# Eight gated rows summed by three VectorE instructions instead of eight, and all sums of half two placed in the first attention half

## The chip, the cores and the metric

The kernel runs on one core of a Trainium2 chip. The metric is the device time of one execution in microseconds (us). A core has five engines that run their own instruction streams and meet at semaphores: PE (TensorE, matrix products), DVE (VectorE), ACT (ScalarE), POOL (GpSimd, which here issues the indirect transfers) and SP (SyncE, which issues most other transfers).

## What is computed

Sixteen sequences of 256 tokens with 128 channels pass through two layers. The first layer is a mixture of 8 experts, a linear attention, and the same mixture again. The second layer, around which the change lies, is a mixture of 160 small experts with 8 chosen per token, a softmax attention, and the same mixture with the same weights again:

```python
x = x + 0.5 * _L1_ffn_ref(_layernorm(x), ...)
x = x + _L1_attn_ref(_layernorm(x), ...)
x = x + 0.5 * _L1_ffn_ref(_layernorm(x), ...)

# in _L1_ffn_ref
probs = sigmoid(x @ router_w.T + expert_bias)
top_w, top_idx = top_k(probs, 8)
top_w = top_w / (sum(top_w) + 1e-09) * 2.5
routed = sum over the 8 chosen experts e of top_w[e] * (silu(x @ w_gate[e].T) @ w_down[e].T)
return routed + shared
```

For every token the kernel must therefore add eight expert outputs of 128 channels, each multiplied by the token's gate for that expert.

## The kernel before

The 4096 tokens are 32 tiles of 128; `x` holds all of them in SBUF as fp32, one tile being 128 partitions by 128 channels. The 160-expert mixture runs on two halves of 16 tiles, and there are two such mixtures, so it runs four times; the code numbers these runs r = 0 to 3 (r = 0 and 1 are the two halves of the first mixture, r = 2 and 3 those of the second). Half one is tiles 0 to 15, half two tiles 16 to 31.

One run has these steps:

- `router1_*`: layer norm, router product, the top eight, and the place of each token's row in a table sorted by expert. `shared_*` adds the shared expert's output to `x`.
- `scatter_gpsimd`: POOL issues 128 indirect transfers (16 tiles by 8 experts) that write the normed tokens to their places in DRAM (`slots_in`).
- `groups_*`: 36 groups of 8 blocks are loaded, turned (line 914), multiplied by the expert's first matrix (926) and second one (938); DVE copies half of the turned tokens (1013), the weights (1020) and the results (1037), and SP stores the results in DRAM (`slots_out`). After every second group DVE does a piece of other work, the *aside*: in r = 0 and 2 the gates of a tile (`gates1_tile`, line 790), in r = 1 and 3 a tile's weighted sum of the other half (`combine`, r = 0 and 2).
- `gather_gpsimd`: POOL issues 128 indirect transfers (line 1063) that bring the eight expert rows of each token of a tile back into `yr`, a ring of three tiles. The gather of a tile waits until the tile three before it has been summed (semaphore `combined`).
- `combine` (lines 990 to 1005) is the weighted sum of one tile: DVE waits for the tile's eight transfers, then eight `scalar_tensor_tensor` (line 1000) each multiply a row of `yr` by its gate and add it to `x`, and `tile_stats` takes the sums for the next layer norm (line 360).

The engines' programs are written out by hand and every engine takes its own in order. Between the groups of r = 1 and those of r = 2, VectorE's order is

```python
groups_vector(c, M1, 1, lambda t: combine(c, M1, 0, t))
ln_stats_vector(c, 6, 0, HALF_TILES)
attn1_vector(c, A1, 0, lambda k: combine(c, M1, 1, k))
ln_stats_vector(c, 7, 0, HALF_TILES)
router1_vector(c, M1, 2)
shared_vector(dve, M1, 2)
for t in range(HALF_TILES // 2, HALF_TILES):
    combine(c, M1, 1, t)
ln_stats_vector(c, 8, HALF_TILES, TILES)
attn1_vector(c, A1, 1, lambda k: [gates1_tile(c, M1, 2, 2 * k + j) for j in range(2)])
```

The softmax attention `attn1_*` takes its sequences ("batches", eight per half); after each batch DVE calls `aside` with the batch's number 0 to 7. In the first half it sums there one tile of half two, tiles 0 to 7 of that half; the other eight come after the router and the shared expert of r = 2. The layer norm of the second attention half (`ln_stats_vector` number 8) needs all sixteen. In the second attention half the aside is the gates of two tiles of r = 2. POOL's program in this place is the gathers of r = 1 and then the scatters of r = 2, in one queue.

Of the kernel before, what the change touches and what calls it, by code (L numbers as in the profile page):

```python
# [14 lines left out]
ALU = mybir.AluOpType  # L15
ACT = mybir.ActivationFunctionType
AX = mybir.AxisListType.X
# [4 lines left out]
P = 128  # L22
BATCH, SEQ, D = 16, 256, 128
# [11 lines left out]
HALF_TILES = TILES // HALVES  # L35
TOP, EXPERTS, INTER = 8, 160, 64
# [103 lines left out]
def build(nc, a, out):  # L140
    with ExitStack() as ctx:
        def sb(name, shape, dt=F32):
            return ctx.enter_context(nc.sbuf_tensor(name, shape, dt))
# [8 lines left out]
        x = sb("x", [P, TILES, D])  # L152
# [43 lines left out]
        gate8 = sb("gate8", [P, HALVES, HALF_TILES * TOP])  # L196
# [8 lines left out]
        def region():  # L205
            inner = ExitStack()

            def within(name, shape, dt=F32):
                return inner.enter_context(nc.sbuf_tensor(name, shape, dt))
            return inner, within  # L210
# [30 lines left out]
        space, at = region()  # L241
# [14 lines left out]
        space, at = region()  # L256
# [9 lines left out]


        yr = sb("yr", [P, 3, TOP, D])
        space, at = region()
        with space:  # L270
            qk_parts1 = at("qk_parts1", [P, 2, 3, SEQ], BF16)
# [28 lines left out]
        def stage_sems(stage, names):  # L300
            return {n: sem(f"{stage}_{n}") for n in names.split()}
# [6 lines left out]
        A1 = stage_sems("attn1", "xn turned hb product weights qk first rest second third bounced stacked0 stacked1 k vp v scored top neg exp tp pt "  # L308
                                "weighed yT turned2 added vset")
        M1 = stage_sems("moe1", "normed turned tokens logits logit masked sigmoid ranked totalled placed rows "  # L310
                                "table tabled tablein0 tablein1 scattered0 scattered1 sup shidden sdown sadded "
                                "x0 x1 x2 x3 w0 w1 w2 w3 gturned gleft gright gup ghidden gdown gout stored0 stored1 stored2 "
                                "fetched0 fetched1 fetched2 uploaded wup combined")
# [42 lines left out]
        def tile_stats(t, count):  # L356

            issued[0] += count
            for j in range(count):
                nc.vector.bn_stats(bst[:, t + j, :], x[:, t + j, :]).then_inc(s_stats, 1)  # L360
# [18 lines left out]
        def ln0_vector(dve, stage):  # L379
            for q in range(QUADS):  # L380
                after(dve, M0["turned"], stage * QUADS + q - 1)
                for j in range(QUAD):
                    last = normalise(xn[:, q % 2, j:j + 1, :], q * QUAD + j)
                last.then_inc(M0["xn"], 1)
# [273 lines left out]
        def own_tiles(r):  # L658
            return (r % HALVES) * HALF_TILES
# [331 lines left out]
        def combine(c, s, r, t):  # L991

            dve = c.eng
            R = r * HALF_TILES + t
            half = r % HALVES
            dve.wait_ge(s[f"fetched{R % 3}"], 16 * TOP * (R // 3 + 1))
            xt = x[:, own_tiles(r) + t, :]
            for k in range(TOP):
                at = t * TOP + k
                ins = nc.vector.scalar_tensor_tensor(xt, yr[:, R % 3, k, :], gate8[:, half, at:at + 1], xt, ALU.mult, ALU.add)  # L1000
                if k < TOP - 1:
                    c.link(ins)
            ins.then_inc(s["combined"], 1)
            dve.wait_ge(s["combined"], R + 1)
            tile_stats(own_tiles(r) + t, 1)

# [843 lines left out]
        @block.vector  # L1850
        def _(dve):
            c = Chain(dve, s_dve)
            nc.vector.memset(fill[:], 0.0).then_inc(s_fill, 1)
            nc.vector.memset(all_ones[:], 1.0).then_inc(s_setup, 1)
            c.link(nc.vector.memset(ones_e[:], 1.0))
            dve.wait_ge(s_x, 16)
            with dve.Fori(0, TILES // 8) as i:
                tile_stats(i * 8, 8)
            issued[0] = TILES
            dve.wait_ge(s_const, CONSTS)  # L1860
            nc.vector.scalar_tensor_tensor(before_own[:], ident[:], TURNED - 1.0, causal[:, 0:P], ALU.mult, ALU.add)\
                .then_inc(s_setup, 1)

            ln_stats_vector(c, 1, 0, TILES)
            ln0_vector(dve, 0)
            router0_vector(c, 0)
            experts0_vector(dve, 0)
            experts0_vector(dve, 1)
            ln_stats_vector(c, 2, 0, TILES)
            attn0_vector(c, A0)  # L1870
            issued[0] = 3 * TILES
            ln_stats_vector(c, 3, 0, TILES)
            ln0_vector(dve, 1)
            router0_vector(c, 1)
            experts0_vector(dve, 2)
            ln_stats_vector(c, 4, 0, HALF_TILES)
            router1_vector(c, M1, 0)
            shared_vector(dve, M1, 0)
            experts0_vector(dve, 3)
            for t in range(HALF_TILES):  # L1880
                gates1_tile(c, M1, 0, t)
            gates1_sums(c, 0)
            ln_stats_vector(c, 5, HALF_TILES, TILES)
            router1_vector(c, M1, 1)
            shared_vector(dve, M1, 1)
            groups_vector(c, M1, 0, lambda t: gates1_tile(c, M1, 1, t))
            gates1_sums(c, 1)
            groups_vector(c, M1, 1, lambda t: combine(c, M1, 0, t))
            ln_stats_vector(c, 6, 0, HALF_TILES)
            attn1_vector(c, A1, 0, lambda k: combine(c, M1, 1, k))  # L1890
            ln_stats_vector(c, 7, 0, HALF_TILES)
            router1_vector(c, M1, 2)
            shared_vector(dve, M1, 2)
            for t in range(HALF_TILES // 2, HALF_TILES):
                combine(c, M1, 1, t)
            ln_stats_vector(c, 8, HALF_TILES, TILES)
            attn1_vector(c, A1, 1, lambda k: [gates1_tile(c, M1, 2, 2 * k + j) for j in range(2)])
            gates1_sums(c, 2)
            ln_stats_vector(c, 9, HALF_TILES, TILES)
            router1_vector(c, M1, 3)  # L1900
            shared_vector(dve, M1, 3)
            groups_vector(c, M1, 2, lambda t: gates1_tile(c, M1, 3, t))
            gates1_sums(c, 3)
            groups_vector(c, M1, 3, lambda t: combine(c, M1, 2, t))
            for t in range(HALF_TILES):
                combine(c, M1, 3, t)
# [83 lines left out]
```

## Time and profile before

| what | us |
|---|---|
| median of 3 runs (2590.78 to 2605.31) | 2595.66 |
| the profiled execution | 2597.86 |
| its span, first to last instruction | 2596.1 |
| VectorE busy (62%) | 1613.5 |
| TensorE busy (64%) | 1668.6 |
| GpSimd busy (44%) | 1130.4 |

The profiled execution takes 1.8 us more than its span. All moments below are in us from the start of that span. No engine is busy throughout; which one sets the time changes from stage to stage, and is read from the waits and the chain of work that ended last.

### The profile page before, as it was taken

The numbers are of one execution on the slowest core, as the hardware profiler recorded it, in microseconds if no ns is written. First come the engines' busy times: TensorE is split into PE (matmuls) and PEld (weight loads), VectorE is DVE, ScalarE is ACT, GpSimd is POOL, SyncE is SP. The second block draws the span as 40 slices with busy tenths as digits, with TensorE's granted clock in tenths as the row PEclk, the third lists the DMA queues.
The fourth block names the chain that finished last, engine by engine and source line by source line (L and its number), as shares of the span: only waits on it lengthen the run. The fifth ranks groups of instructions, "written<-read, shape, count | busy, mean of one in ns | idle before, by whom it ended". The sixth has DMA issues, their size and how long they took to land.

```text
span 2596.1 us, 44646 instructions
## 1 busy us (share of the span) xinstructions
PE 1668.6 (64%) x13030; PEld 1278.4 (49%) x13030; DVE 1613.5 (62%) x5376; ACT 878.9 (34%) x1805; POOL 1130.4 (44%) x1159
## 2 busy tenths in 40 slices
PE   3785788888885956357767757741666677677200
PEld 3563565566665645346656644430445566555200
DVE  5563455555544579847767766773777677677433
ACT  2673444444442726112222136620664222122000
POOL 1441000000001417777646633427771674566476
PEclk9897899999996978678877768775887788778655
DMA  9744667766640804469989853402433798899322
GB/s 341 205 114 82 111 112 121 121 110 108 118 89 5 203 19 134 133 206 323 298 256 297 279 143 88 79 15 64 123 113 94 237 323 269 277 281 279 104 61 56
DMA packets 364086, 414.81 MB, mean 160 GB/s; under 512 B 49700, under 2 KB 298600, under 8 KB 363880
## 3 DMA queue, kind: packets, MB, share of 16 engines
q1 hardware_dynamic: 281576, 323.85, 47.3%
q0 software_dynamic: 32768, 67.17, 8.8%
q10 hardware_dynamic: 49536, 21.38, 3.3%
q8 instruction: 88, 1.44, 0.2%
q14 instruction: 118, 0.97, 0.1%
HBM read 237.88 MB, written 174.33 MB: 159 GB/s over the span
## 4 chain that ended last, share of the span: by engine, by line
PE 27%; issue 25%; DVE 22%; POOL 13%; DMA 5%; ACT 3%; SPq 2%; DVEq 2%; ACTq 1%; POOLq 0%
POOL yr L1063 6%; POOL slots_in L1051 5%; PE bank L914 5%; PE bank L926 5%; DVE junk L790 4%; DVE x L1000 4%; PE bank L938 4%; DVE yg L1037 2%; DMA k_rows<-bounce 2%; DVE score L1020 2%; PE bank L1469 2%; DVEq L852 1%; DVE top L1658 1%; POOL qk_parts L1350 1%; SPq L1093 1%
## 5 line engine op out<-in xcount | busy, mean ns | idle before, releaser
L1063 POOL DMA_INDIRECT yr<-slots_out,row x512 | 485.1, 947 | 416.3 <-DVE x L1000 152.5
L1051 POOL DMA_INDIRECT slots_in<-xn_all,into x512 | 498.3, 973 | 281.9 <-issue 172.6
L914 PE MATMUL bank<-ident,xg 128*128 128x128 f32 x1152 | 201.0, 331 | 231.7 <-DVE half_T L1013 146.9
L914 PEld LDWEIGHTS bank<-ident,xg 128*128 128x128 f32 x1152 | 158.3, 168 | 254.6 <-issue 213.6
L1037 DVE COPY yg<-bank 128x512 f32<-128x512 f32 x288 | 184.4, 683 | 155.7 <-PE bank L938 139.4
L1000 DVE SCALAR_TENSOR_TENSOR x<-yr,gate,x 128x128 f32<-128x128 f32 x512 | 180.3, 352 | 161.7 <-DMA yr<-slots_out,row 145.8
L961 ACT ACTIVATE half_T<-bank 128x512 f32<-128x512 f32 x144 | 86.0, 597 | 549.9 <-PE bank L914 377.8
L1350 POOL TENSOR_TENSOR qk_parts<-qk_rest,qk_parts 128x512 bf16<-128x512 f32 x32 | 37.0, 1177 | 495.8 <-ACT qk_parts L1278 495.8
L1361 DVE SCALAR_TENSOR_TENSOR score<-score,causal 128x384 f32<-128x384 f32 x256 | 134.6, 567 | 184.2 <-ACT score L1263 184.1
L926 PE MATMUL bank<-half_T,score 128*64 128x128 f32 x2304 | 208.2, 339 | 0.0
L938 PE MATMUL bank<-wd,score 64*128 64x128 f32 x2304 | 186.7, 308 | 0.0
L926 PEld LDWEIGHTS bank<-half_T,score 128*64 128x64 f32 x2304 | 166.3, 173 | 33.9 <-issue 33.6
L938 PEld LDWEIGHTS bank<-wd,score 64*128 64x128 f32 x2304 | 159.1, 210 | 30.6 <-issue 30.6
L790 DVE SCALAR_TENSOR_TENSOR junk<-place,pick 128x160 f32<-128x160 f32 x512 | 161.8, 381 | 0.0
L1263 ACT ACTIVATE score<-bank 128x384 f32<-128x384 f32 x256 | 111.2, 488 | 117.5 <-PE bank L1116 117.5
L1020 DVE COPY score<-up_all 128x64 f32 x1152 | 139.8, 214 | 13.1 <-issue 12.9
L1136 PE MATMUL bank<-score,v 128*64 128x256 f32 (+1 forms) x1024 | 119.4, 357 | 31.3 <-DVE score L1361 22.5
L625 DVE SCALAR_TENSOR_TENSOR xn<-bank,spread 128x512 f32<-128x512 f32 x128 | 88.1, 691 | 81.1 <-DMA spread<-roots 39.9
L1569 ACT ACTIVATE prob<-bank,negtop 128x256 f32<-128x256 f32 x256 | 109.8, 495 | 83.3 <-DVE negtop L1661 83.3
L1658 DVE TENSOR_REDUCE top<-bank 128x2 f32<-128x512 f32 x128 | 88.0, 687 | 75.9 <-PE bank L1459 75.9
L1013 DVE COPY half_T<-bank 128x512 f32<-128x512 f32 x144 | 98.3, 683 | 54.0 <-PE bank L914 46.8
L1469 PE MATMUL bank<-ident,prob 128*128 128x128 f32 x512 | 99.9, 329 | 42.5 <-ACT prob L1569 41.0
(193 smaller groups left out, 3426.4 us busy)
## 6 DMA issues: line engine op xcount, KB each, us to landing
xg<-slots_in SPq DMA_DIRECT2D x144, 512.0 KB
slots_out<-yg SPq DMA_DIRECT2D x144, 512.0 KB
spread<-roots SPq DMA_DIRECT2D x32, 1024.0 KB, 8.8
slots_in<-fill SPq DMA_DIRECT2D x16, 1536.0 KB, 5.3
slots_in<-fill SPq DMA_DIRECT2D x6, 3072.0 KB, 26.6
wd<-in_moe_experts ACTq DMA_DIRECT2D x576, 32.0 KB
wd<-in_moe_experts SPq DMA_DIRECT2D x576, 32.0 KB
bounce<-qk_parts SPq DMA_DIRECT2D x32, 384.0 KB, 3.0
```

The lines of the kernel that those rows point to most:

```text
L790: c.add(nc.vector.scalar_tensor_tensor(junk1[:, k % 4, :], place1[:, t, :], place8[:, half, at:at + 1], pick1[:, t, :], ALU.is_equal, ALU. ...
L914: last = nc.tensor.transpose(bank[j // QUAD][:, (j % QUAD) * P:(j % QUAD + 1) * P], xg[:, G % 4, j * D:(j + 1) * D], ident[:])
L926: last = nc.tensor.matmul(bank[2 + G % 2][e * INTER:(e + 1) * INTER, (j // 2) * P:(j // 2 + 1) * P], wu[:, G % 3, j, :], xgT[:, G % 2, j * ...
L938: last = nc.tensor.matmul(bank[4 + 2 * (G % 2) + e][:, (j // 2) * P:(j // 2 + 1) * P], hidT[rows, G % 2, (j // 2) * P:(j // 2 + 1) * P], w ...
L1000: ins = nc.vector.scalar_tensor_tensor(xt, yr[:, R % 3, k, :], gate8[:, half, at:at + 1], xt, ALU.mult, ALU.add)
L1020: last = nc.vector.tensor_copy(wu[:, G % 3, tile, :], up_all[:, bass.ds(places[tile], INTER)])
L1037: nc.vector.tensor_copy(own[:, e], bank[4 + 2 * (G % 2) + e][:].rearrange("p (k d) -> p k d", d=D))\
L1051: nc.gpsimd.indirect_dma_start(slots_in, bass.IndirectOffsetOnAxis(into8[:, half, at:at + 1], 0), xn_all[:, own_tiles(r) + t, :], None).th ...
L1063: nc.gpsimd.indirect_dma_start(yr[:, R % 3, k, :], None, slots_out[half], bass.IndirectOffsetOnAxis(row8[:, half, at:at + 1], 0))\
L1136: nc.tensor.matmul(vals[p % 2][rows, cols], v0[:, own, jt, h * E0:(h + 1) * E0], w, start=(jt == 0), stop=(jt == 1))
L1361: nc.vector.scalar_tensor_tensor(w, w, 1.0, causal[:], ALU.add, ALU.mult).then_inc(s["masked"], 1)
L1469: last = nc.tensor.transpose(turns[h % 2][:, jt * SEQ + it * P:jt * SEQ + (it + 1) * P], prob[:, h % 4, it, jt * P:(jt + 1) * P], ident[:])
```

## The change

`combine` becomes three instructions: one product of the tile's 8 by 128 gathered values with their gates, in place in `yr` (the gate is repeated along the 128 channels), one `tensor_reduce` that adds the eight rows into a new tile `ysum`, reading `yr` with the expert index innermost, and one add into `x`. Each waits for the one before.

Second, in the first attention half the aside of batch k sums the tiles 2k-1 and 2k (batch 0 only tile 0), tile 15 follows behind the attention's last instruction, and the loop behind the shared expert goes.

```diff
+        ysum = sb("ysum", [P, 2, D])
...
-            xt = x[:, own_tiles(r) + t, :]
-            for k in range(TOP):
-                at = t * TOP + k
-                ins = nc.vector.scalar_tensor_tensor(xt, yr[:, R % 3, k, :], gate8[:, half, at:at + 1], xt, ALU.mult, ALU.add)
-                if k < TOP - 1:
-                    c.link(ins)
-            ins.then_inc(s["combined"], 1)
+            xt, rows = x[:, own_tiles(r) + t, :], yr[:, R % 3]
+            gates = gate8[:, half, t * TOP:(t + 1) * TOP].unsqueeze(2).broadcast_to([P, TOP, D])
+            c.link(nc.vector.tensor_tensor(rows, rows, gates, ALU.mult))
+            c.link(nc.vector.tensor_reduce(ysum[:, R % 2, :], rows.rearrange("p k d -> p d k"), AX, ALU.add))
+            nc.vector.tensor_tensor(xt, xt, ysum[:, R % 2, :], ALU.add).then_inc(s["combined"], 1)
...
-            attn1_vector(c, A1, 0, lambda k: combine(c, M1, 1, k))
+            attn1_vector(c, A1, 0, lambda k: [combine(c, M1, 1, t) for t in (2 * k - 1, 2 * k) if t >= 0])
+            combine(c, M1, 1, HALF_TILES - 1)
             ln_stats_vector(c, 7, 0, HALF_TILES)
             router1_vector(c, M1, 2)
             shared_vector(dve, M1, 2)
-            for t in range(HALF_TILES // 2, HALF_TILES):
-                combine(c, M1, 1, t)
```

VectorE at the end of the last batch of the first attention half, where `den`, `out` and `x` are the attention's own last steps. Before, one sum of eight instructions (the row with x8) stands there:

```order
L1661 TENSOR_SCALAR negtop<-top 128x2
L1000 SCALAR_TENSOR_TENSOR x<-yr,gate,x 128x128 x8
L360 BN_STATS bst<-x 128x6
L1676 RECIPROCAL den<-bank 128x16
L1679 TENSOR_TENSOR out<-bank,den 128x128 x2
L1685 TENSOR_TENSOR x<-out,x 128x256
```

With the change (its line numbers are those of the changed file, one or so off from before):

```order
L1660 TENSOR_SCALAR negtop<-top 128x2
L1000 TENSOR_TENSOR yr<-yr,gate 128x1024
L1001 TENSOR_REDUCE ysum<-yr 128x128
L1002 TENSOR_TENSOR x<-x,ysum 128x128
L361 BN_STATS bst<-x 128x6
L1000 TENSOR_TENSOR yr<-yr,gate 128x1024
L1001 TENSOR_REDUCE ysum<-yr 128x128
L1002 TENSOR_TENSOR x<-x,ysum 128x128
L361 BN_STATS bst<-x 128x6
L1675 RECIPROCAL den<-bank 128x16
```

Two sums, of three instructions each, now stand ahead of the attention's last steps; the reduce writes 128 values and reads 1024.

VectorE from the shared expert of r = 2 (the `x4` row that adds it to `x`) to the layer norm of the second attention half, before:

```order
L809 SCALAR_TENSOR_TENSOR x<-bank,x 128x512 x4
L1000 SCALAR_TENSOR_TENSOR x<-yr,gate,x 128x128 x8
L360 BN_STATS bst<-x 128x6
L1000 SCALAR_TENSOR_TENSOR x<-yr,gate,x 128x128 x8
L360 BN_STATS bst<-x 128x6
...
L1000 SCALAR_TENSOR_TENSOR x<-yr,gate,x 128x128 x8
L360 BN_STATS bst<-x 128x6
L341 TENSOR_TENSOR lnt<-bst 128x16
```

and with the change:

```order
L810 SCALAR_TENSOR_TENSOR x<-bank,x 128x512 x4
L342 TENSOR_TENSOR lnt<-bst 128x16
L343 TENSOR_TENSOR lnt<-bst 128x16
L344 TENSOR_TENSOR lnt<-bst 128x16
L345 TENSOR_SCALAR mean<-lnt 128x16
```

The eight sums between the two are gone from here. No instruction of another engine moves within its own program.

## Rows read from the trace of the kernel before

Columns: part 4 of the page gives shares of the span; a row of a group gives line, engine, operation, operands, count, then busy us, mean ns of one, and idle us before them with what ended it. A row of a window gives the stretch and its length, busy us (instructions) of PE, PEld, DVE, ACT and POOL, the granted TensorE clock as a share of full speed, DMA share and GB/s. A row of a timeline gives start, duration, engine, line and operation.

**Rows 1.** The page, parts 4 and 5: chain by engine, and the weighted sums

```profile
PE 27%; issue 25%; DVE 22%; POOL 13%; DMA 5%; ACT 3%; SPq 2%; DVEq 2%; ACTq 1%; POOLq 0%
L1000 DVE SCALAR_TENSOR_TENSOR x<-yr,gate,x 128x128 f32<-128x128 f32 x512 | 180.3, 352 | 161.7 <-DMA yr<-slots_out,row 145.8
```

**Rows 2.** The chain that ended last by line, 1346.26 to 1518 us

```profile
by line: DVE x L1000 24.0%; PE bank L914 16.4%; PE bank L926 15.2%; PE bank L938 12.4%; issue 10.6%; DVEq L852 6.9%; DVE score L1020 6.5%; DVE yg L1037 4.2%; DVE half_T L1013 2.5%; DVEq L1020 1.0%; DVE bst L360 0.3%; DVEq L125 0.0%
```

**Rows 3.** Windows over fifteen periods of each of the four grouped-expert stages

```profile
1157.80:1310.85 153.05, 117.50 (x1196) 98.95 (x1198) 117.63 (x564) 34.38 (x61) 100.03 (x104) 0.83 0.92 298
1346.26:1515.82 169.56, 122.21 (x1196) 103.52 (x1198) 127.02 (x458) 34.49 (x61) 101.91 (x108) 0.80 0.88 273
2054.67:2211.52 156.85, 117.96 (x1196) 100.33 (x1198) 118.58 (x565) 34.38 (x61) 96.72 (x101) 0.83 0.90 292
2248.52:2418.81 170.29, 121.43 (x1180) 103.02 (x1182) 127.04 (x458) 34.64 (x61) 99.86 (x106) 0.79 0.87 270
```

**Rows 4.** Timeline of DVE: one aside of the second grouped-expert stage

```profile
1346.26 3.05 DVE L1000 SCALAR_TENSOR_TENSOR x<-yr,gate,x 128x128 f32<-128x128 f32 x8
...
1349.56 0.67 DVE L1013 COPY half_T<-bank 128x512 f32<-128x512 f32 x1
```

**Rows 5.** Timeline of DVE between the shared expert and the second attention half

```profile
1741.68 3.05 DVE L1000 SCALAR_TENSOR_TENSOR x<-yr,gate,x 128x128 f32<-128x128 f32 x8
...
1796.65 3.06 DVE L1000 SCALAR_TENSOR_TENSOR x<-yr,gate,x 128x128 f32<-128x128 f32 x8 [6.48 <-DMA yr<-slots_out,row]
1799.75 0.29 DVE L360 BATCH_NORM_STATS2 bst<-x 128x6 f32<-128x128 f32 x1
1800.08 0.19 DVE L341 TENSOR_TENSOR lnt<-bst 128x16 f32<-128x16 f32 x1
```

**Rows 6.** Timeline of POOL: the last gather of half two, the first scatter

```profile
1794.01 0.94 POOL L1063 DMA_INDIRECT yr<-slots_out,row  x1 [0.30 <-issue]
1795.26 1.00 POOL L1051 DMA_INDIRECT slots_in<-xn_all,into  x1 [0.30 <-issue]
```

**Rows 7.** Windows over the batches of the two attention halves

```profile
1562.98:1693.88 130.90, 91.96 (x650) 62.06 (x650) 92.98 (x266) 85.59 (x207) 57.09 (x61) 0.80 0.39 84
1579.94:1659.94 80.00, 57.01 (x378) 39.63 (x377) 53.99 (x154) 50.70 (x124) 30.19 (x32) 0.77 0.39 87
1685.41:1693.88 8.47, 5.03 (x49) 2.67 (x48) 6.35 (x22) 4.41 (x9) 5.69 (x7) 0.89 0.18 47
1837.75:1966.72 128.97, 83.39 (x606) 58.38 (x610) 100.64 (x406) 81.23 (x199) 91.36 (x95) 0.83 0.36 104
1857.72:1937.77 80.05, 50.72 (x379) 36.14 (x377) 62.05 (x246) 50.63 (x124) 60.83 (x63) 0.85 0.38 112
1937.77:1966.72 28.95, 20.18 (x144) 13.44 (x146) 24.46 (x107) 18.14 (x44) 15.40 (x16) 0.77 0.28 79
```

**Rows 8.** Timeline of DVE: the gate sums of one batch of the second attention half

```profile
1917.42 0.39 DVE L790 SCALAR_TENSOR_TENSOR junk<-place,pick 128x160 f32<-128x160 f32 x1
...
1922.44 0.59 DVE L368 TENSOR_SCALAR xn<-x,mean,rstd 128x128 f32<-128x128 f32 x2
```

**Rows 9.** DVE groups by line and shape: prices of the new operations

```profile
L1692 DVE TENSOR_TENSOR qk_rest<-qk_T,qk_parts 128x512 f32<-128x512 f32 x16 | 11.1, 695 | 17.2 <-ACT qk_parts L1595 13.6 <-ACT qk_T L1597 3.6
L801 DVE TENSOR_TENSOR gate<-gate,gsum 128x128 f32<-128x128 f32 x4 | 1.2, 291 | 0.1
L431 DVE TENSOR_REDUCE wsum<-gate 128x32 f32<-128x256 f32 x2 | 0.8, 420 | 0.1
L342 DVE TENSOR_TENSOR lnt<-bst 128x16 f32<-128x16 f32 x6 | 1.1, 178 | 0.0
L342 DVE TENSOR_TENSOR lnt<-bst 128x32 f32<-128x32 f32 x3 | 0.6, 208 | 0.0
L352 DVE TENSOR_TENSOR lnt<-lnt,var 128x16 f32<-128x16 f32 x6 | 1.0, 174 | 0.2
L352 DVE TENSOR_TENSOR lnt<-lnt,var 128x32 f32<-128x32 f32 x3 | 0.6, 192 | 0.1
```

## The prediction

> **What bounds the kernel now.** I read the chain of waits first, then, stage by stage, the windows and VectorE's timeline. No engine bounds the whole: the chain that ended last is 27% TensorE, 22% VectorE, 13% GpSimd and 25% issue [rows 1]. So each edit is priced in its own stage, at four places.
>
> In the grouped-expert stages with sums (r = 1 and 3) the chain runs through the weighted sums: 24.0% of it, its largest part, although VectorE is also idle there [rows 2]. DVE does the sum between two of its own steps for the next groups, and TensorE waits for those. A window over fifteen periods of two groups takes 153.05 and 156.85 us where the aside is a tile's gates (r = 0, 2), 169.56 and 170.29 where it is a tile's sum (r = 1, 3) [rows 3]: 1.10 and 0.90 more per period. The sum's aside lasts 3.30 us, 1346.26 to 1349.56 [rows 4]; two gate asides last 5.02, so one 2.51 [rows 8]. 0.79 us more of aside cost 1.10 and 0.90 us of period: a microsecond on this aside costs 1.39 or 1.13 us, in the mean 1.26.
>
> Between the shared expert of r = 2 and the second attention half lie 58.4 us, 1741.68 to 1800.08, in which VectorE sums eight tiles and mostly waits for their rows (the last one waited 6.48 us) [rows 5]. GpSimd sets that pace, one transfer each 0.94 + 0.30 = 1.24 us, 9.92 per tile, and the rows of a tile lie ready 2.64 us after its last issue starts (1794.01 to 1796.65) [rows 5, 6].
>
> In the attention halves the two engines alternate. The same four batches take 80.00 us in the first half, with an aside of 3.30, and 80.05 in the second, with 5.02 [rows 7, 8]: there the longer aside came with a granted clock of 0.85 in place of 0.77, which cancels it. So the work of a batch outside its aside is 16.7 us in one and 15.0 in the other.
>
> The tail, 16 sums behind the last group, is paced by the same gathers (9.92 us a tile against 3.30 of summing); only its last sum counts.
>
> **The price of the new sum.** The old one takes 3.10 us, 1796.65 to 1799.75, of which 0.04 is the step to the next instruction, plus 0.20 to the end of the aside [rows 4, 5]. For the new one no row has the size, so I extend rows.
>
> - Product, 1024 elements: 192 ns at 32 elements and 695 at 512 give 1.048 ns per element [rows 9], so 0.695 + 512 x 1.048 = 1.23 us. That one operand repeats an element costs nothing: 128 elements with a repeated operand took 291 ns [rows 9], on the same line.
> - Last add, 128 elements: 0.29 us [rows 9].
> - Three steps between instructions: 0.12 us.
> - The reduce, 1024 elements read: the dear unknown. The near row reads 256 neighbouring elements in 420 ns [rows 9]. At 1.048 ns the rest makes 1.23 us: the lower end. But here each element lies 512 bytes from the one read before it (128 fp32). The trace has one line that skips: line 342 reads one of six fp32 values per tile, 24 bytes apart. From 16 to 32 elements it grows from 178 to 208 ns, 1.88 ns per element, and line 352, the same operation on neighbours, from 174 to 192, 1.13 [rows 9]. So the skipping read runs at not much over half speed. I take 2.0 ns, between 1.88 and twice the plain rate, 2.10, as the first 16 elements hide part of it: 0.152 fixed (420 less 256 x 1.048) + 1024 x 2.0 = 2.20 us. Upper end: three plain steps, 3.14 ns, 3.37 us.
>
> The Trainium skill has a rule on either side. "SBUF — State Buffer", Specifications (TRN2), says that SBUF is read in lines of 16 bytes, with at least two reads per line wanted for full bandwidth and a penalty for each new line; line 342 agrees, and by that rule the reduce is the dear one. "VectorE: DVE Perf Modes", Mode 1× (REGULAR), has one result per cycle and counts odd strides among what works there; by it I estimate (1024 + 151) / 0.96 = 1.22 us, and the sum below would be that of rival B.
>
> The new sum is then 1.23 + 2.20 + 0.29 + 0.12 = 3.84 us, its aside 4.04: **0.74 us longer** than before, though it has five instructions fewer.
>
> **The change part by part**
>
> - *The 58.4 us go.* All sixteen sums stand ahead; the second half's layer norm follows the shared expert at once. The scatters of r = 2 keep their place: before they began 4.8 us ahead of that layer norm (1795.26) [rows 5, 6], held by the gathers; now they are held by the places that DVE computes, and the second half runs beside them as before. **-58.4**.
> - *The first attention half grows.* From the first aside to the last one the second half took 128.97 us with seven asides of 5.02, so 93.83 without [rows 7, 8]. With one aside of one sum and six of two: 4.04 + 6 x 8.08 + 93.83 = 146.35. Behind it come the last double aside, 8.08, the attention's closing steps, 8.47 - 3.30 = 5.17 [rows 4, 7], and tile 15, 4.04. Together 163.64 against 130.90 [rows 7]: **+32.7**. In its favour I take the second half's 15.0 us outside the aside, as a longer gap stood there too; with the first half's 16.7 four batches add 6.8.
> - *Do the gathers keep up?* Two tiles take 19.8 us, a batch 8.08 + 15.0 = 23. At the short end: tiles 12 to 15 may go from the first sum of batch 5 on; rows of tile 15 are there 3.84 + 39.7 - 1.24 + 2.64 = 44.9 us after that batch's aside begins. DVE comes to it after 28.95 - 10.04 + 16.16 [rows 7, 8], then 8.08 and 5.17: 48.3 us. No wait.
> - *The sums in r = 1 and 3.* 32 asides, 0.74 longer, by 1.26: **+29.8** (26.8 to 32.9 by the two factors).
> - *The tail.* One last sum: **+0.7**. The other 15 hide behind the gathers, 9.92 a tile; without that cover they would cost 11.
>
> Sum: -58.4 + 32.7 + 29.8 + 0.7 = +4.8. The profiled execution took 2597.86 us, 2.2 above the median of the runs, so 2602.7 on its own scale and **2600** as a median. What the move gives, the dearer sum takes back. At 1.88 ns it is 7.4 lower (0.13 us on 16 asides, on 32 x 1.26, and on one), at 2.10 5.7 higher; with the factors and the clock this case's own range is 2589 to 2614.
>
> **The rivals**
>
> *B, the reduce reads at the plain rate.* The sum takes 2.87, its aside 3.07, 0.23 less than before. First half: 3.07 + 6 x 6.14 + 93.83, then 6.14 + 5.17, a wait of 1.5 for tile 15 (by the same count rows at 43.9, DVE at 42.5), and 3.07: 149.6, so +18.7. Stages r = 1 and 3: -9.3. Tail -0.2. With -58.4: -49.2, 2546. For it: one single stream is read, where line 342 reads two, and that line has few elements. Against it: the 1.88.
>
> *C, the skipping read is dearer still*, on the other side: 512 bytes may meet what 24 bytes do not. At the upper end the sum takes 5.01, the aside 5.21, +1.91. First half +51.5, stages +77.0, tail +1.9, less 58.4: +72, 2668. It decides from a reduce of about 2.34 us on (each 0.1 us costs 5.7, and 8.2 are missing to +13). For it: no row skips so far. Against it: no row shows a skip that costs more than 1.88 ns.
>
> *D, the change doesn't do what it says*: the first half's sums wait for GpSimd and the 58.4 us only move there. Against it: 23 us a batch and 19.8 of gathering. Its price, the 1.5 us of B or a few more, lies within A.
>
> **How the numbers follow.** A measurement tells about 0.5%, 13 us, from no change. A (the sum above): 0.63, of which 0.04 below -13 and 0.11 above +13. B: 0.27, all faster. C: 0.10, all slower. Faster 0.31, same 0.48, slower 0.21. The range reaches from B to the upper end of A, 2546 to 2614; it leaves out C and half of B's lower side, about 0.2.
>
> **What would show it.** Right: a reduce of 2.1 to 2.3 us and a product of 1.2; periods in r = 1 and 3 some 0.9 us longer; 160 to 167 us from the first aside of the first half to its layer norm; that of the second half within a microsecond of the shared expert. Wrong: a reduce near 1.2 (B) or above 2.34 (C); DVE idle on transfers inside the first half (D); batches that keep the 16.7 us.

## The result, and the profile after

| kernel | median, us | lowest to highest | runs |
|---|---|---|---|
| before | 2595.99 | 2583.12 to 2605.31 | 12 |
| with the change | 2582.39 | 2577.70 to 2589.24 | 12 |

The medians differ by 13.6 us. The ratio is 0.9953, with a 95% interval of 0.9936 to 0.9969: the change makes the kernel faster by about half a per cent, right at the bound that the prediction drew for "no change". The forecast was 2600, 17.6 us too slow and on the other side of the time before. The 2582 lies inside the wide range, but below the 2589 to 2614 that the likeliest case was given.

The profiled execution took 2578.59 us with a span of 2576.8 (before: 2597.86 and 2596.1). First the groups of VectorE by line and shape: the three instructions of the new sum. A row gives count, busy us and mean ns of one.

```profile
L1000 DVE TENSOR_TENSOR yr<-yr,gate 128x1024 f32<-128x1024 f32 x64 | 78.3, 1224 | 109.4 <-DMA yr<-slots_out,row 109.4
L1001 DVE TENSOR_REDUCE ysum<-yr 128x128 f32<-128x1024 f32 x64 | 120.4, 1882 | 2.2
L1002 DVE TENSOR_TENSOR x<-x,ysum 128x128 f32<-128x128 f32 x64 | 18.7, 292 | 2.2
```

The product (1224) and the add (292) are as forecast (1230 and 290). The reduce takes 1882 ns where the prediction put 2200. That is the number on which everything below turns.

Windows of the changed kernel: the fifteen periods of r = 1 and of r = 3, the first attention half, and the batches of the second, cut as in [rows 3, 7].

```profile
1346.65:1525.17 178.52, 125.45 (x1196) 107.25 (x1194) 135.88 (x383) 34.70 (x61) 106.14 (x108) 0.78 0.82 259
2220.76:2398.98 178.22, 124.04 (x1188) 105.84 (x1188) 135.74 (x384) 34.73 (x61) 107.22 (x107) 0.78 0.82 260
1571.93:1729.82 157.89, 88.62 (x650) 61.81 (x650) 127.16 (x258) 85.76 (x207) 106.00 (x104) 0.79 0.39 89
1817.13:1946.65 129.52, 82.52 (x606) 58.47 (x610) 101.01 (x407) 81.08 (x199) 91.28 (x95) 0.83 0.36 104
```

A period of r = 1 and 3 is now 178.52 / 15 = 11.90 and 11.88 us, where it was 11.30 and 11.35 [rows 3]. From the first aside of the first attention half to its layer norm it is 157.89, where it was 130.90; the batches of the second half (129.52) stand as they were (128.97) [rows 7].

VectorE's timeline, with five places in it: one aside of r = 1; the last double aside of the first attention half; tile 15 behind that half; the layer norm that follows; and the shared expert of r = 2 with the layer norm of the second half.

```profile
1346.65 1.21 DVE L1000 TENSOR_TENSOR yr<-yr,gate 128x1024 f32<-128x1024 f32 x1
...
1350.34 0.67 DVE L1012 COPY half_T<-bank 128x512 f32<-128x512 f32 x1
...
1713.58 1.22 DVE L1000 TENSOR_TENSOR yr<-yr,gate 128x1024 f32<-128x1024 f32 x1
...
1721.03 0.24 DVE L1675 RECIPROCAL den<-bank 128x16 f32<-128x16 f32 x1
...
1726.00 1.23 DVE L1000 TENSOR_TENSOR yr<-yr,gate 128x1024 f32<-128x1024 f32 x1 [0.86 <-DMA yr<-slots_out,row]
...
1729.82 0.19 DVE L342 TENSOR_TENSOR lnt<-bst 128x16 f32<-128x16 f32 x1
...
1776.97 2.48 DVE L810 SCALAR_TENSOR_TENSOR x<-bank,x 128x512 f32<-128x512 f32 x4 [1.69 <-PE bank L826]
1779.37 0.17 DVE L342 TENSOR_TENSOR lnt<-bst 128x16 f32<-128x16 f32 x1
```

The aside lasts 1346.65 to 1350.34, 3.69 us (3.30 before [rows 4]), a double one 1713.58 to 1721.03, 7.45. Tile 15 waits 0.86 us for its rows, the only wait for rows in this half. Between the shared expert (1776.97) and the layer norm of the second half (1779.37) nothing stands any more; before, 58.4 us did [rows 5].

The same moments in both traces tell where the time went. Each line is after less before, and the step from one to the next is what the stretch between them costs or gives:

| moment | before | after | difference | step |
|---|---|---|---|---|
| r = 1: first aside | 1346.26 | 1346.65 | +0.4 | |
| r = 1: last aside | 1515.82 | 1525.17 | +9.4 | **+9.0** |
| first attention half: first aside | 1562.98 | 1571.93 | +9.0 | -0.4 |
| its layer norm | 1693.88 | 1729.82 | +35.9 | **+27.0** |
| layer norm of the second half | 1800.08 | 1779.37 | -20.7 | **-56.7** |
| end of the second half's batches | 1966.72 | 1946.65 | -20.1 | +0.6 |
| r = 3: first aside | 2248.52 | 2220.76 | -27.8 | -7.7 |
| r = 3: last aside | 2418.81 | 2398.98 | -19.8 | **+7.9** |
| end of the span | 2596.1 | 2576.8 | -19.3 | +0.5 |

The bold steps are the change. The -7.7 falls in the groups of r = 2, where no code differs. In the eight traces of this study (before, after and the six kernels below), the first copies of `half_T` in r = 2 and in r = 3 lie 187.5 to 194.6 us apart: this trace has the shortest stretch, that of before the longest, the six others 189.1 to 191.6. So these 7.7 us are put down to scatter, and the medians of the runs (-13.6) stand nearer to the bold steps (-12.3 with the tail's +0.5) than the two profiled executions do (-19.3).

The chain that ended last, r = 1 of the changed kernel from 1346.65 to 1528 us, by line:

```profile
by line: PE bank L915 16.6%; PE bank L927 15.6%; DVE ysum L1001 14.5%; PE bank L939 14.1%; issue 9.1%; DVE yr L1000 8.9%; DVE score L1019 6.3%; DVEq L853 5.8%; DVE yg L1036 3.9%; DVE x L1002 2.2%; DVE half_T L1012 2.1%; DVEq L1019 1.0%; DVE
```

The sum's three lines hold 14.5 + 8.9 + 2.2 = 25.6% of this chain, where its one line held 24.0% [rows 2]: the weighted sum is still the largest single item.

### The profile page after: what moved, and what is told of

Its sections match the earlier page's. It is cut to its first block, busy times and chain, and to the rows that moved or that the text cites. A ratio compares the mean times of both kernels' runs of the same rounds, so it can differ in the third digit from the quotient of the medians.

```text
span 2576.8 us, 44326 instructions
## 1 busy us (share of the span) xinstructions
PE 1664.3 (65%) x13030; PEld 1281.9 (50%) x13030; DVE 1651.7 (64%) x5056; ACT 878.7 (34%) x1805; POOL 1146.8 (45%) x1159
## 4 chain that ended last, share of the span: by engine, by line
PE 27%; issue 24%; DVE 23%; POOL 13%; DMA 5%; ACT 3%; SPq 2%; DVEq 2%; ACTq 1%; POOLq 0%
POOL yr L1062 6%; PE bank L915 5%; POOL slots_in L1050 5%; PE bank L927 5%; DVE junk L791 4%; PE bank L939 4%; DVE ysum L1001 3%; DMA k_rows<-bounce 2%; DVE yr L1000 2%; DVE yg L1036 2%; DVE score L1019 2%; DVEq L853 1%; PE bank L1468 1%; POOL qk_parts L1349 1%; SPq L1092 1%
## 5 line engine op out<-in xcount | busy, mean ns | idle before, releaser
L1062 POOL DMA_INDIRECT yr<-slots_out,row x512 | 502.1, 981 | 327.7 <-issue 146.2
L915 PE MATMUL bank<-ident,xg 128*128 128x128 f32 x1152 | 210.6, 343 | 239.2 <-DVE half_T L1012 163.0
L915 PEld LDWEIGHTS bank<-ident,xg 128*128 128x128 f32 x1152 | 168.0, 177 | 262.0 <-issue 222.1
L927 PE MATMUL bank<-half_T,score 128*64 128x128 f32 x2304 | 203.0, 333 | 0.0
L1000 DVE TENSOR_TENSOR yr<-yr,gate 128x1024 f32<-128x1024 f32 x64 | 78.3, 1224 | 109.4 <-DMA yr<-slots_out,row 109.4
L1468 PE MATMUL bank<-ident,prob 128*128 128x128 f32 x512 | 99.4, 328 | 47.2 <-ACT prob L1568 45.9
```

The source lines that it names most:

```text
L915: last = nc.tensor.transpose(bank[j // QUAD][:, (j % QUAD) * P:(j % QUAD + 1) * P], xg[:, G % 4, j * D:(j + 1) * D], ident[:])
L927: last = nc.tensor.matmul(bank[2 + G % 2][e * INTER:(e + 1) * INTER, (j // 2) * P:(j // 2 + 1) * P], wu[:, G % 3, j, :], xgT[:, G % 2, j * ...
L1000: c.link(nc.vector.tensor_tensor(rows, rows, gates, ALU.mult))
L1062: nc.gpsimd.indirect_dma_start(yr[:, R % 3, k, :], None, slots_out[half], bass.IndirectOffsetOnAxis(row8[:, half, at:at + 1], 0))\
L1468: last = nc.tensor.transpose(turns[h % 2][:, jt * SEQ + it * P:jt * SEQ + (it + 1) * P], prob[:, h % 4, it, jt * P:(jt + 1) * P], ident[:])
```

## The experiments

Two questions were open. First, is the reduce's price all that the forecast had wrong, so that the terms of its sum, its factor of 1.26 and its count for the attention half hold with the true price? Second, why does the reduce cost 1.88 us, when 1024 neighbouring elements by the prediction's lower end would cost 1.23?

**1. The move alone.** The old sum of eight instructions, in the new places.

```diff
 against the kernel before
-attn1_vector(c, A1, 0, lambda k: combine(c, M1, 1, k))
+attn1_vector(c, A1, 0, lambda k: [combine(c, M1, 1, t) for t in (2 * k - 1, 2 * k) if t >= 0])
+combine(c, M1, 1, HALF_TILES - 1)
...
-for t in range(HALF_TILES // 2, HALF_TILES):
-    combine(c, M1, 1, t)
```

> The eight-instruction sum as before, with all sums of half two in the first attention half. Theory 1 (the move gives what the prediction booked, and the new sum takes most of it back): asides of 3.30 and 6.60 us, so the first attention half takes 3.30 + 6 x 6.60 + 93.83 + 6.60 + 5.17 + 3.30 = 151.8 us from its first aside to its layer norm, +20.9 on before; the 58.4 us go; the grouped stages r = 1 and 3 keep their 11.3 us per period. Together -37, about 2559 (ratio 0.986). Theory 2 (the move itself gives little, because the sums only wait for the gathers in another place, and the change's 13.6 us are all it is worth): about 2582 (0.995), with VectorE idle on transfers inside the first attention half.

Measured: 2557.03 us (2553.94 to 2557.88, 5 runs) beside 2597.49 for the kernel before (20 runs); ratio 0.9841, interval 0.9806 to 0.9876. Its windows over fifteen periods of r = 1 and 3, and VectorE's timeline from the first aside of the first attention half to the layer norm of the second:

```profile
1345.49:1516.12 170.63, 121.72 (x1192) 103.28 (x1192) 127.16 (x459) 34.47 (x61) 101.61 (x108) 0.80 0.88 271
2206.55:2376.38 169.83, 123.14 (x1198) 104.34 (x1198) 127.05 (x459) 34.52 (x61) 101.79 (x108) 0.80 0.87 273
```

```profile
1562.55 2.28 DVE L1000 SCALAR_TENSOR_TENSOR x<-yr,gate,x 128x128 f32<-128x128 f32 x6
...
1711.77 2.29 DVE L1000 SCALAR_TENSOR_TENSOR x<-yr,gate,x 128x128 f32<-128x128 f32 x6 [1.24 <-DMA yr<-slots_out,row]
...
1715.20 0.19 DVE L341 TENSOR_TENSOR lnt<-bst 128x16 f32<-128x16 f32 x1
...
1761.58 2.48 DVE L809 SCALAR_TENSOR_TENSOR x<-bank,x 128x512 f32<-128x512 f32 x4 [1.57 <-PE bank L825]
1763.98 0.17 DVE L341 TENSOR_TENSOR lnt<-bst 128x16 f32<-128x16 f32 x1
```

The periods are 11.38 and 11.32, as before. The first half takes 1562.55 to 1715.20, 152.65 us; then nothing stands between the shared expert and the layer norm of the second half. So the move gives 40.5 us by itself (the interval reaches some 9 us to either side), and this version is faster than both kernels: the new sum makes it worse.

**2. The new sum alone**, in the old places: the same edit the other way, on the changed kernel.

```diff
 against the changed kernel
-attn1_vector(c, A1, 0, lambda k: [combine(c, M1, 1, t) for t in (2 * k - 1, 2 * k) if t >= 0])
-combine(c, M1, 1, HALF_TILES - 1)
+attn1_vector(c, A1, 0, lambda k: combine(c, M1, 1, k))
...
+for t in range(HALF_TILES // 2, HALF_TILES):
+    combine(c, M1, 1, t)
```

> The three-instruction sum with the sums where they stood before. Theory 1 (the new sum costs 0.4 us more than the old one, and the grouped stages r = 1 and 3 multiply that by about 1.4): periods there of 11.9 us in place of 11.3, 32 x 0.57 = +18; eight asides in the first attention half 0.4 longer each, +3; the stretch behind the shared expert and the tail stay paced by the gathers, +1. Together +22, about 2618 (ratio 1.0085). Theory 2 (the two edits help each other, or the sum is neutral because the engines wait anyway): within 5 us of 2596.

Measured: 2617.09 us (2608.66 to 2622.43, 9 runs); ratio 1.0068, interval 1.0042 to 1.0093, slower by 19.6. Its windows of r = 1 and 3, and VectorE's timeline in the stretch behind the shared expert (first sum, last sum, layer norm):

```profile
1347.58:1525.39 177.81, 125.58 (x1206) 107.16 (x1204) 135.78 (x383) 34.72 (x61) 105.48 (x108) 0.79 0.82 261
2263.35:2441.32 177.97, 123.92 (x1180) 105.78 (x1182) 135.91 (x384) 33.73 (x60) 104.61 (x106) 0.79 0.82 258
```

```profile
1755.92 1.22 DVE L1000 TENSOR_TENSOR yr<-yr,gate 128x1024 f32<-128x1024 f32 x1
...
1813.18 1.23 DVE L1000 TENSOR_TENSOR yr<-yr,gate 128x1024 f32<-128x1024 f32 x1 [6.27 <-DMA yr<-slots_out,row]
...
1817.00 0.19 DVE L342 TENSOR_TENSOR lnt<-bst 128x16 f32<-128x16 f32 x1
```

The periods are those of the changed kernel, 11.85 and 11.86, and the stretch behind the shared expert still ends on the gathers: the last sum waits 6.27 us for its rows. Yet it takes 61.1 us (1755.92 to 1817.00) in place of 58.4. Two of GpSimd's issues in it, at 1759.64 and 1791.98, take 2.00 us in place of 0.94; each begins just after a product has begun (1759.62 and 1791.94). They account for 2.1 of the 2.7 us. The two parts alone make -40.5 + 19.6 = -20.9, where both together made -13.6. The 7.3 us between lie within the intervals (the first experiment's alone is some 9 us to either side), so whether the two parts act on each other is not shown.

**3. The skip put into the product's writes.** The product writes the eight values of a channel side by side, 32 bytes from one written value to the next, and the reduce then reads neighbours.

```diff
 against the changed kernel
+yturn = sb("yturn", [P, D, TOP])
...
-c.link(nc.vector.tensor_tensor(rows, rows, gates, ALU.mult))
-c.link(nc.vector.tensor_reduce(ysum[:, R % 2, :], rows.rearrange("p k d -> p d k"), AX, ALU.add))
+c.link(nc.vector.tensor_tensor(yturn[:].rearrange("p d k -> p k d"), rows, gates, ALU.mult))
+c.link(nc.vector.tensor_reduce(ysum[:, R % 2, :], yturn[:], AX, ALU.add))
```

> As the changed kernel, but the product is written with the eight rows of a channel side by side (each element 32 bytes from the one written before it), into a tile of its own, and the reduce reads neighbours. Theory 1 (the skipping read is what the reduce pays for, and a skipping write is free): product 1.22 us, reduce 1.23 in place of 1.88, asides of 3.1 and 6.1; periods of r = 1 and 3 about 11.0; about 36 us less than the changed kernel, 2546 to 2550. Theory 2 (a skipping write pays like a skipping read): product 1.9, reduce 1.23, the time of the changed kernel, 2582. Theory 3 (the reduce is slow by its size or its many short sums, whatever the order): product 1.2 and reduce 1.9, again 2582.

Measured: 2599.76 us (2591.15 to 2606.26, 12 runs); ratio 1.0002, interval 0.9981 to 1.0024. The groups by line and shape, and VectorE's timeline in the tail:

```profile
L1001 DVE TENSOR_TENSOR yturn<-yr,gate 128x1024 f32<-128x1024 f32 x64 | 128.2, 2003 | 121.6 <-DMA yr<-slots_out,row 121.6
L1002 DVE TENSOR_REDUCE ysum<-yturn 128x128 f32<-128x1024 f32 x64 | 78.1, 1220 | 2.2
```

```profile
2445.24 1.99 DVE L1001 TENSOR_TENSOR yturn<-yr,gate 128x1024 f32<-128x1024 f32 x1 [6.70 <-DMA yr<-slots_out,row]
...
2455.78 2.00 DVE L1001 TENSOR_TENSOR yturn<-yr,gate 128x1024 f32<-128x1024 f32 x1 [6.65 <-DMA yr<-slots_out,row]
```

The reduce falls to 1220 ns and the product rises from 1224 to 2003: a write that skips costs about what a read that skips does, and the aside is 0.12 us longer than in the changed kernel (3.82). But the time isn't that of the changed kernel: it is 17 us more, and the aside explains 7 of them at most (0.12 x 57.3); in the grouped stages the periods are 11.91 and 11.93, hardly above the 11.90 and 11.88 of the changed kernel. Part of the rest lies in the tail, whose tiles are 2455.78 - 2445.24 = 10.54 us apart here. In the changed kernel four in a row begin at 2440.24, 2450.18, 2460.58 and 2470.43, in the mean 10.06 apart (over the whole tail it is 10.61 here and 10.02 there). POOL's timeline shows why:

```profile
2445.14 0.94 POOL L1063 DMA_INDIRECT yr<-slots_out,row  x1 [0.30 <-issue]
2446.38 1.54 POOL L1063 DMA_INDIRECT yr<-slots_out,row  x1 [0.30 <-issue]
2448.22 0.94 POOL L1063 DMA_INDIRECT yr<-slots_out,row  x1 [0.30 <-issue]
```

An issue that starts while the product runs (2445.24 to 2447.23) takes 1.54 us in place of 0.94, and ends 0.69 after the product does. From the last copy of `half_T` to the end this kernel takes 190.9 us, the changed one 182.9: 8 of the 17 us. Where the other 9 lie was not settled.

**4. Prices, measured by themselves.** The changed kernel, with one extra instruction behind each of twelve sums of the tail, where VectorE waits for rows anyway; they read data that nobody uses any more and write where nobody reads. `every(step, count)` takes one fp32 value in `step`; `add` is a reduce of eight, `mul` a product.

```diff
 against the changed kernel
+if n == 0: add(flat[:, 0:8 * P].rearrange("p (d k) -> p d k", k=8), P)
+elif n == 1: add(every(2, P), P)
+elif n == 2: add(every(4, P), P)
+elif n == 3: add(every(6, 80), 80)
+elif n == 4: add(every(8, 64), 64)
+elif n == 5: add(eight.rearrange("p k d -> p d k"), P)
+elif n == 6: add(flat[:, 0:8 * 132].rearrange("p (k d) -> p d k", k=8)[:, 0:P, :], P)
+elif n == 7: mul(big.rearrange("p (k d) -> p k d", k=8), eight, gates)
+elif n == 8: mul(big.rearrange("p (d k) -> p k d", k=8), eight, gates)
+elif n == 9: mul(big[:, 0:640].rearrange("p (d k) -> p d k", k=8), every(6, 80), every(6, 80))
...
+elif n == 11: mul(big[:, 0:512], flat[:, 0:512], flat[:, 512:1024])
```

The probe left out of the diff (n = 10) multiplies one operand read in 32-byte steps by one of neighbours.

> The changed kernel, with twelve extra VectorE instructions that compute nothing the result needs, one behind each of the first twelve sums of the tail, where VectorE waits 6 us for the next tile anyway. They read tiles that are no longer used: reduces of eight to one with the elements read 4, 8, 16, 24 and 32 bytes apart (1024, 1024, 1024, 640 and 512 elements), 512 and 528 bytes apart (1024), and products that write neighbours, write 32 bytes apart (1024), read both operands 24 bytes apart (640), one operand 32 bytes apart (512), and neighbours (512). Theory 1 (the price is in reads that leave their surroundings, from a distance of 16 or 24 bytes on, and one stream pays about 1.7 ns per element): 4 and 8 bytes 1.05 ns per element, 24 bytes and more 1.7, for 512 as for 528 bytes. Theory 2 (the distance of 512 bytes is a special one): 528 bytes cheaper than 512. Theory 3 (the reduce is slow by itself): the reduce of neighbours takes 1.88 us too. For the two streams 24 bytes apart the row of the kernel before says 1.88 ns per element.

One run, 2590.56 us. VectorE's timeline, the twelve probes in order (L1017 is `add`, L1020 `mul`):

```profile
2435.47 1.20 DVE L1017 TENSOR_REDUCE up_all<-xg 128x128 f32<-128x1024 f32 x1
...
2445.45 1.20 DVE L1017 TENSOR_REDUCE up_all<-xg 128x128 f32<-128x1024 f32 x1
...
2455.59 1.93 DVE L1017 TENSOR_REDUCE up_all<-xg 128x128 f32<-128x1024 f32 x1
...
2465.60 1.25 DVE L1017 TENSOR_REDUCE up_all<-xg 128x80 f32<-128x640 f32 x1
...
2475.67 1.05 DVE L1017 TENSOR_REDUCE up_all<-xg 128x64 f32<-128x512 f32 x1
...
2485.62 1.85 DVE L1017 TENSOR_REDUCE up_all<-xg 128x128 f32<-128x1024 f32 x1
...
2495.63 1.91 DVE L1017 TENSOR_REDUCE up_all<-xg 128x128 f32<-128x1024 f32 x1
...
2505.62 1.21 DVE L1020 TENSOR_TENSOR up_all<-xg,gate 128x1024 f32<-128x1024 f32 x1
...
2515.65 1.98 DVE L1020 TENSOR_TENSOR up_all<-xg,gate 128x1024 f32<-128x1024 f32 x1
...
2526.23 1.27 DVE L1020 TENSOR_TENSOR up_all<-xg 128x640 f32<-128x640 f32 x1
...
2536.26 1.06 DVE L1020 TENSOR_TENSOR up_all<-xg 128x512 f32<-128x512 f32 x1
...
2546.38 0.68 DVE L1020 TENSOR_TENSOR up_all<-xg 128x512 f32<-128x512 f32 x1
```

| probe | step, bytes | elements | us |
|---|---|---|---|
| reduce | 4 / 8 / 16 | 1024 | 1.20 / 1.20 / **1.93** |
| reduce | 24 | 640 | 1.25 |
| reduce | 32 | 512 | 1.05 |
| reduce | 512 / 528 | 1024 | 1.85 / 1.91 |
| product of neighbours | 4 | 1024, 512 | 1.21, 0.68 |
| product, writes skip | 32 | 1024 | 1.98 |
| product, both reads skip | 24 | 640 | 1.27 |
| product, one read skips | 32 | 512 | 1.06 |

The price is a step, not a slope in the distance: every other element is free, every fourth costs 0.73 us more per 1024, and 512 bytes cost no more than 16. From 512 to 1024 elements at steps of 16 bytes or more the reduces grow by 0.80 to 0.88 us, 1.6 to 1.7 ns per element; neighbours grow by (1.21 - 0.68) / 512, 1.04 ns. One operand that skips costs about the same as two: less the prediction's fixed 0.152 us, 1.06 us for 512 elements and 1.27 for 640 are 1.77 and 1.75 ns per element. The write, tried at 32 bytes only, costs a little more than the reads (1.98 beside 1.85 to 1.93). A step of 528 bytes is no cheaper than one of 512, so that particular distance is not what costs.

The Trainium skill, "SBUF — State Buffer", Specifications (TRN2), gives SBUF lines of 16 bytes, with at least two hits per line needed for full bandwidth and a penalty for each new line: the run agrees, with 1.20 us at two values per 16 bytes and 1.93 at one. "VectorE: DVE Perf Modes", Mode 1× (REGULAR), counts odd strides among what works at one result per cycle, from which the prediction estimated 1.22 us; the measured 1.88 decides against that estimate.

**5. A longer aside.** The changed kernel, with a reduce of 128 elements behind each sum that stands in r = 1 and of 512 behind each in r = 3 (the sums there are those of r = 0 and 2).

```diff
 against the changed kernel
+pad = sb("pad", [P, 64])
...
 tile_stats(own_tiles(r) + t, 1)
+if r in (0, 2):
+    count = 128 if r == 0 else 512
+    c.link(nc.vector.tensor_reduce(pad[:, 0:count // 8], up_all[:, 0:count].rearrange("p (d k) -> p d k", k=8), AX, ALU.add))
```

> The changed kernel with one idle reduce of neighbours behind each weighted sum in the grouped stages: 128 elements in r = 1 (about 0.3 us more of aside) and 512 in r = 3 (about 0.75 us more). So far the period there was 10.3 us at an aside of 2.5, 11.3 at 3.30, 11.9 at 3.70 and 11.9 at about 3.85 (the product written 32 bytes apart). Theory 1 (a microsecond of aside costs about 1.4 us of period at any length): 12.3 in r = 1 and 12.95 in r = 3. Theory 2 (the factor over 1 comes from how the granted clock falls in a period, and beyond 3.7 us it has no more to take): about 1 us per us or less from 3.85 on, 12.1 in r = 1 and 12.5 in r = 3.

One run, 2602.22 us. Its windows over fifteen periods of r = 1 and r = 3:

```profile
1347.64:1530.76 183.12, 126.50 (x1200) 107.45 (x1196) 139.26 (x398) 34.96 (x60) 106.01 (x109) 0.78 0.81 253
2230.94:2422.13 191.19, 127.56 (x1190) 108.33 (x1188) 146.26 (x400) 34.93 (x61) 104.36 (x107) 0.77 0.78 241
```

The periods are 183.12 / 15 = 12.21 and 191.19 / 15 = 12.75, each between what the two theories gave. They are read together with those of the sixth experiment, below.

**6. The plain reading order.** The reduce reads the product as it is stored, eight neighbours at a time. It thus leaves out the sum per channel: what it adds to `x` is not the routed experts' output. The inputs of r = 2 and 3 differ by that, those of r = 1 do not.

```diff
 against the changed kernel
-c.link(nc.vector.tensor_reduce(ysum[:, R % 2, :], rows.rearrange("p k d -> p d k"), AX, ALU.add))
+c.link(nc.vector.tensor_reduce(ysum[:, R % 2, :], rows.rearrange("p k d -> p (k d)").rearrange("p (d k) -> p d k", k=TOP), AX, ALU.add))
```

> The changed kernel with the reduce reading the product's 1024 elements in the order in which they lie, so that it adds eight neighbouring channels of one row in place of the eight rows of one channel: the routed experts' outputs are not summed per channel any more, every instruction and its size stays. It is rival B made to run. Theory 1 (the reading order alone made the prediction's sum and the change's result): reduce 1.22 in place of 1.88, aside 3.05 in place of 3.70, periods of r = 1 and 3 about 11.0; about -49 on before, 2545 to 2552, and faster than the move with the eight-instruction sum (2557). Theory 2 (reading order is a part only, the rest being the wait for the three linked instructions): between 2560 and 2582.

Measured: 2546.50 us (2540.59 to 2546.76, 5 runs) beside 2592.37 (9 runs); ratio 0.9813, interval 0.9791 to 0.9836. The reduce by line and shape, the windows of r = 1 and 3, and VectorE's timeline from the first aside of the first attention half to its layer norm:

```profile
L1001 DVE TENSOR_REDUCE ysum<-yr 128x128 f32<-128x1024 f32 x64 | 78.1, 1220 | 2.2
```

```profile
1341.89:1506.49 164.60, 120.29 (x1188) 102.06 (x1186) 126.02 (x383) 34.70 (x61) 102.97 (x108) 0.81 0.91 281
2197.24:2362.71 165.47, 122.04 (x1196) 103.32 (x1194) 125.66 (x384) 34.69 (x61) 102.94 (x107) 0.80 0.90 279
```

```profile
1553.76 1.22 DVE L1000 TENSOR_TENSOR yr<-yr,gate 128x1024 f32<-128x1024 f32 x1
...
1689.41 1.23 DVE L1000 TENSOR_TENSOR yr<-yr,gate 128x1024 f32<-128x1024 f32 x1 [1.78 <-DMA yr<-slots_out,row]
...
1699.42 1.22 DVE L1000 TENSOR_TENSOR yr<-yr,gate 128x1024 f32<-128x1024 f32 x1 [2.86 <-DMA yr<-slots_out,row]
...
1702.59 0.18 DVE L342 TENSOR_TENSOR lnt<-bst 128x16 f32<-128x16 f32 x1
```

This is rival B made to run: a reduce of 1.22 us. B was worked out as -49.2 us, 2546, with a first half of 149.6. Measured are -45.9 us, 2546.50, and a first half of 148.8 (1553.76 to 1702.59), with waits for the rows of tiles 14 and 15 (1.78 and 2.86), where B had counted 1.5 for tile 15. So the match of the half's total hides 3.1 us more of waiting, made up for elsewhere in the half.

Together with the experiments before it this gives six lengths of aside and the periods that belong to them, each from one profiled execution:

| kernel | aside, us | period r = 1 | period r = 3 |
|---|---|---|---|
| plain order | 3.05 | 10.97 | 11.03 |
| move alone | 3.30 | 11.38 | 11.32 |
| changed | 3.70 | 11.90 | 11.88 |
| turned product | 3.82 | 11.91 | 11.93 |
| longer aside, r = 1 | 4.00 | 12.21 | |
| longer aside, r = 3 | 4.39 | | 12.75 |

A microsecond of aside costs (12.21 - 10.97) / 0.95 = 1.31 us in r = 1 and (12.75 - 11.03) / 1.34 = 1.28 in r = 3. All points, those of the turned product among them, lie within 0.1 us of these two straight lines, so no bend shows and the prediction's 1.26 holds within this scatter.

## Why the prediction was wrong

**The step that failed is the price of the reduce**, the one that the prediction had named as the dear unknown: 2.20 us taken, 1.88 measured. The near row was line 342 with its step of 24 bytes, which grows by 1.88 ns per element from 16 to 32 [rows 9]. The prediction rounded this up to 2.0, since the first 16 elements "hide part of it". The chip's figure is (1882 - 152) / 1024 = 1.69 ns with the prediction's own fixed part: a growth of 30 ns between two rows of 178 and 208 overstated the slope, and the correction went the wrong way. Two reads at the same 24 bytes took 1.27 us for 640 elements, so from the row of 32 on they grow by (1272 - 208) / 608 = 1.75 ns. The trace of before had a warning: line 341, which reads `bst` with the same step, grows from 186 to 212 ns, 1.63 per element, while line 343 grows as line 342 does. Every term that grows with the aside was too large by it. With the prediction's own factors, 57.3 in all (5.7 us for each 0.1), an aside of 3.70 in place of 4.04 is worth 0.34 x 57.3 = 19.5 us, and 4.8 - 19.5 = -14.7, where the medians give -13.6. That these meet within 1.1 us is in part luck: the four places below, added up as the two profiled executions show them, make -11.2.

Point by point:

- *The 58.4 us go.* They do. The step in the table is -56.7, as the router and the shared expert took 1.8 us longer beside it (49.55 us from one layer norm to the other, where 47.8 stood ahead of the sums).
- *The first half grows by 32.7.* It grew by 27.0. With asides of 3.70 the prediction's formula gives 3.70 + 6 x 7.40 + 93.83 = 141.9 from the first to the last aside, and the trace has 141.65 (1571.93 to 1713.58). So the 15.0 us a batch, taken from the second half, were the right choice against 16.7. The granted clock of 0.85 that the prediction had seen beside it did not come with it: four batches, 1590.20 to 1679.54, take 89.34 us, 14.9 each outside the aside, at a granted clock of 0.81. TensorE is busy for 50.2 us of them, as in the second half before (50.7) and unlike the first (57.0); why is not shown.
- *Do the gathers keep up?* Almost. The sum of terms has them ahead by 1.7 us at tile 15 when the aside is 3.70, and the trace has a wait of 0.86: this step was 2.6 us off. VectorE comes to tile 15 0.7 us sooner than counted, and the rows come 1.9 later (at 1726.00, 46.46 us after the aside of batch 5 begins at 1679.54, where the terms give 44.6). Most of this is in the issues, whose price was taken from rows without a product beside them: from the first issue of tile 12 (1683.31) to the last of tile 15 (1723.41) it is 40.10 us, where 31 steps of 1.24 make 38.44. The first of them begins while a product runs (1683.29 to 1684.50) and takes 2.00 us in place of 0.94.
- *The sums in r = 1 and 3: +29.8.* By the windows it is (8.96 + 7.93) x 16 / 15 = 18.0 us. The factor was nearly good: 32 x 0.40 x 1.26 = 16.1. The length was not.
- *The tail: +0.7.* It is +0.5, and the other fifteen sums stay hidden.
- *The rivals.* B was not this kernel, but its sum held within 4 us (-49.2 against -45.9) once the reduce read neighbours. C is out: no distance costs more than 16 bytes do. D is out but for the 0.86 us. Case A's mechanism was the one that ran; its own range began at 2589, since it took 1.88 ns for the least that a skip could cost.

So the move gives 40.5 us, and the sum in three instructions takes 25.4 of them back (2582.39 less 2557.03, the medians of the two versions with the move; in the old places it cost 19.6). It has five instructions fewer, and makes each aside 0.40 us longer.

## What to carry to other kernels

Count elements and their steps, not instructions: eight short instructions on neighbours (3.10 us) beat three long ones, as one of the three reads only one value from each 16 bytes that it touches. When a small term is multiplied by many places (57 here), measure it in the shape it will have, or leave the forecast as wide as the rows that it is extended from. And try the two halves of a change apart: here the move alone gives about three times what both give together.

## What the runs showed of the hardware

- VectorE on fp32 in SBUF, 1024 elements per partition: 1.20 us for a reduce at steps of 4 and 8 bytes, 1.85 to 1.93 at 16, 512 and 528, and 1.98 to 2.00 for a product that writes at steps of 32.
- An indirect transfer's issue on GpSimd can be held by a running VectorE product. In the changed kernel 60 issues of gathers begin while a product of a sum runs and take 0.94 to 2.00 us, 1.24 in the mean; the 30 that begin while a reduce runs all take 0.94 to 0.95. In the run with the probes, POOL's timeline has these two issues:

```profile
2456.73 0.94 POOL L1104 DMA_INDIRECT yr<-slots_out,row  x1 [0.30 <-issue]
...
2516.79 1.52 POOL L1104 DMA_INDIRECT yr<-slots_out,row  x1 [0.31 <-issue]
```

The first begins inside the reduce of 1.93 us (2455.59 to 2457.52) and takes 0.94 us. The second begins inside the product of 1.98 us (2515.65 to 2517.63), which reads two operands from SBUF, and takes 1.52, ending 0.68 after it. The Trainium skill, "SBUF — State Buffer", Who interferes with whom, says that a VectorE instruction with two inputs in SBUF contends with a GpSimd instruction that reads SBUF, and that `tensor_reduce` never contends on Trainium2: these two rows agree with it.
